# Two experts layers with a sequence mixing between them: the mixing's subtractions, buffers and step plan are changed

## The chip, the cores and the metric

The program runs on 1 core of one Trainium2 chip. The metric is the device time of one execution in microseconds, median of several runs.

## The reference

Two layers over x, 64 sequences of 64 tokens with 256 channels (4096 tokens), each layer in two residual branches behind a layer norm. The order is: attention over heads, then experts (16, the best 6 of each token, hidden width 176, and one shared expert), then the mixing, then experts again (64, best 8, hidden width 96). The mixing runs along each sequence (k are the normalised rows of x, v is the context; w and u are one number a channel):

```python
def step(carry, kv_t):
    p, q, o = carry
    kt, vt = kv_t
    no = jnp.maximum(o, u + kt)
    A = jnp.exp(o - no)
    E = jnp.exp(u + kt - no)
    y = (A * p + E * vt) / (A * q + E)
    no2 = jnp.maximum(w + o, kt)
    A2 = jnp.exp(w + o - no2)
    E2 = jnp.exp(kt - no2)
    return ((A2 * p + E2 * vt, A2 * q + E2, no2), y)
```

Then x becomes `x + tanh(gate) * y`, and the second experts follow on its norm.

## The kernel before

Tokens stand in 32 tiles of 128, in 8 groups of 4 tiles. The program is cut into stages that every engine ends together: A (projections), B (attention), G0 (shared expert, routing of the first experts), M (the first experts and, woven into them, the mixing and the routing of the second experts), H1 (the second experts), I1 (the last sums). The change lies in M.

**The first experts.** Tokens are sorted by expert into 208 tiles of 128 rows. Each engine's program is one list of 308 steps (`MIX_STEPS`), written out by hand; every engine works through it in order and meets the others by semaphores alone. At step j PE turns tile j's rows (`tr`, L1194), turns the hidden rows of tile j-3 (`turn`, L1202), makes the hidden layer of tile j-1 (`up`: a bias matmul L1208, then L1211) and the output of tile j-4 (`down`, L1221). ACT copies both turned blocks out in one go (`pair`, L1555), does the Silu of tile j-1 (`gate`, L1561) and scales the output of tile j-4 (`result`, L1567). DVE multiplies the hidden halves of tile j-1 (`hidden`, L2237). POOL scatters the output rows of tile j-5 with an indirect DMA (`store`, L882) from a ring of 13 buffers. SP brings in rows by four tiles, ring of 4. From step `sums_from(g)` on, the results of group g are read back by ACT's queue (`token_in`, which waits until all stores of that group have landed) and summed by DVE (`add_token`, L2249 to L2259).

**The mixing** is done for a unit: one group, one half of the channels, as a [128 channels x 8 sequences x 64 steps] tile; 16 units, each starting 12 steps after the one before (`MIX0` = 68), over one set of buffers (`w_k`, `w_o`, `w_a2`, `w_e2`, `w_q`, `w_l`, `w_y`). With p the step within a unit: PE turns the keys (p = 0, L1265), ACT copies them out (1), DVE finds the running maximum with two scans (2, L2326), PE makes two differences as matmuls with the identity and its negative `minus` (3 and 4), ACT takes their Exp (5), DVE scans the weights' sums (6), ACT takes Ln (7), PE makes a third difference of three terms (8), ACT two Tanh (9), DVE scans the values and mixes (10 and 11, L2366 to L2384), PE turns the result back (12, L1298), DVE adds it to x (13, L2390). One difference is:

```python
for i, a in enumerate(plus):
    pe.matmul(ps[:, bank, :], ident[:], a, start=(i == 0), stop=False)
return pe.matmul(ps[:, bank, :], minus[:], less, start=False, stop=True)
```

PSUM banks 6 and 7 serve all of the mixing and the second routing, so their matmuls also wait for one another's readers.

**The second routing** of group g runs over steps `ROUTE0` + 24g + p: statistics (2), their deviation by Ln and Exp on ACT (5), tails and scales on DVE (6; `row_tails` waits until the sends of group g-2 have landed, since two groups share a buffer), norm on ACT (7 and 8), turns and copies (9 to 11), logits (14, L1322), choices (15 to 19), ranks (20), slots (21 to 23, L1984). `key_deviations` and `keys_normalised` prepare a group's keys from six steps before its first unit. From `SEND0` + 24g on (step 116 for group 0), POOL sends the group's 32 row blocks to their slots (`send`, L848), 4 every 3 steps behind that step's `store`; before each group it waits until the group before has landed (`landed`) and until the slots are known. After step 308 the stages meet, and H1 starts: its first two buffers are the ones the sends read (`dispatched_from`), so its second batch of tiles waits for the last group's sends.

ACT loads a table whenever the next function is not in the one that is loaded (rows ACT_TABLE_LOAD).

## Time and profile before

| | us |
|---|---|
| median of 3 runs (2063.78 to 2072.36) | 2064.96 |
| the profiled execution | 2062.18 |
| its span, first to last instruction | 2060.5 |

| engine | busy us | share |
|---|---|---|
| PE (matmul) | 1701.9 | 83% |
| DVE | 1035.2 | 50% |
| ACT | 875.4 | 42% |
| POOL | 1036.2 | 50% |

The mean granted clock of PE is 0.912 of full speed. Busy time counts instructions as the profiler saw them; a wait that ends at another engine's semaphore is shown as idle with that engine's line behind it. The stretch from about 560 to 1530 us is stage M with the sends that end it.

### The profile page before, as it was taken

What the parts mean: (1) busy time and instruction counts of PE and PEld (TensorE: products, weight loads), DVE (VectorE), ACT (ScalarE), POOL (GpSimd) and SP (SyncE); (2) the same over time, 40 slices, a digit from 0 to 9 for tenths busy, and PEclk for the clock granted to TensorE, in tenths of its full rate; (3) what the DMA queues carried; (4) which work ended last, traced back from release to release, by engine and by line L of the source; (5) the groups of instructions that cost most, each with busy time, mean ns of one, the idle gap of its engine ahead of it and who ended that gap; (6) DMA issues with size and microseconds to landing.
All of it is one profiled execution on the core that took longest, in us unless ns stands there. A gap on an engine that the chain in (4) does not pass through costs nothing. (4 is left out here: it accounts for less than half of the span.)

```text
span 2060.5 us, 35469 instructions
## 1 busy us (share of the span) xinstructions
PE 1701.9 (83%) x9514; PEld 1255.4 (61%) x9514; DVE 1035.2 (50%) x3391; ACT 875.4 (42%) x2059; POOL 1036.2 (50%) x1023
## 2 busy tenths in 40 slices
PE   7989977877699999888888898565129999999992
PEld 3466655545377766666666666332129988888872
DVE  3132345666522334464646454554415567777774
ACT  3412222222144565655565555613115554555541
POOL 5040007577743332226565555635656666666662
PEclk9999997988899999999999999766559999999996
DMA  9836648973576765647574544652836678888884
GB/s 306 255 105 163 149 117 297 357 278 124 191 274 220 283 226 191 225 170 254 198 261 140 185 164 146 227 203 83 336 122 195 198 237 275 278 285 296 285 276 166
DMA packets 246480, 450.23 MB, mean 219 GB/s; under 512 B 92976, under 2 KB 175072, under 8 KB 243680
## 3 DMA queue, kind: packets, MB, share of 16 engines
q1 hardware_dynamic: 170736, 243.03, 37.0%
q0 software_dynamic: 47856, 147.81, 19.5%
q10 hardware_dynamic: 27712, 57.28, 8.2%
q8 instruction: 80, 1.31, 0.3%
q14 instruction: 96, 0.79, 0.1%
HBM read 282.46 MB, written 241.80 MB: 254 GB/s over the span
## 5 line engine op out<-in xcount | busy, mean ns | idle before, releaser
L882 POOL DMA_INDIRECT y_b<-h_y,h_ix x314 | 317.4, 1011 | 163.9 <-issue 119.0
L882 POOL DMA_INDIRECT y_a<-h_y,h_ix x208 | 209.6, 1008 | 340.8 <-ACT h_y L1567 306.2
L848 POOL DMA_INDIRECT xs_b<-h_x,slot_of x256 | 255.0, 996 | 149.9 <-issue 86.8
L1211 PE MATMUL ps<-w_all,h_pair 128*128 x832 | 291.1, 473 | 0.0
L1130 PE MATMUL ps<-w_all,h_xT 128*128 x1280 | 266.9, 332 | 0.0
L2237 DVE TENSOR_TENSOR h_h<-ps,h_sg 128x176 f32<-128x176 f32 x208 | 70.8, 341 | 356.6 <-ACT h_sg L1561 354.2
L848 POOL DMA_INDIRECT xs_a<-h_x,slot_of x192 | 190.2, 990 | 118.8 <-issue 57.9
L1221 PE MATMUL ps<-w_all,h_pair 89*128 (+1 forms) x832 | 218.6, 385 | 1.3 <-ACT h_pair L1555 1.3
L1130 PEld LDWEIGHTS ps<-w_all,h_xT 128*128 128x128 f32 x1280 | 203.7, 193 | 2.5 <-issue 1.8
L1510 ACT COPY h_xT<-ps 128x256 f32<-128x256 f32 x320 | 119.2, 373 | 199.3 <-PE ps L1123 199.3
L1147 PE MATMUL ps<-w_all,h_hT 96*128 x640 | 195.3, 386 | 3.0 <-DVE h_y L2170 1.0
L1221 PEld LDWEIGHTS ps<-w_all,h_pair 89*128 89x128 f32 (+1 forms) x832 | 161.2, 194 | 59.2 <-issue 5.2
L1211 PEld LDWEIGHTS ps<-w_all,h_pair 128*128 128x128 f32 x832 | 153.7, 196 | 49.8 <-issue 4.3
L1123 PE MATMUL ps<-ident,h_x 128*128 128x128 f32 x640 | 125.3, 277 | 60.5 <-DMA h_x<-xs_b 60.3
L1555 ACT COPY h_pair<-ps 128x512 f32<-128x512 f32 x211 | 123.6, 586 | 100.5 <-PE ps L1202 97.4
L2170 DVE TENSOR_SCALAR h_y<-ps,h_sum 128x256 f32<-128x256 f32 x314 | 149.5, 476 | 4.5 <-PE ps L1147 3.3
L1123 PEld LDWEIGHTS ps<-ident,h_x 128*128 128x128 f32 x640 | 89.6, 143 | 99.7 <-DMA h_x<-xs_b 54.7
L2163 DVE TENSOR_TENSOR h_h<-ps,h_sg 128x96 f32<-128x96 f32 x320 | 81.8, 256 | 130.6 <-ACT h_sg L1516 128.3
L1567 ACT ACTIVATE h_y<-ps,h_sum 128x256 f32<-128x256 f32 x208 | 98.7, 474 | 110.2 <-PE ps L1221 110.1
L1064 PE MATMUL ps<-h_y,e_w 128*128 128x512 f32 (+1 forms) x192 | 98.5, 667 | 38.4 <-DVE e_h L2053 38.0
L1147 PEld LDWEIGHTS ps<-w_all,h_hT 96*128 96x128 f32 x640 | 111.7, 192 | 12.0 <-issue 11.2
L1516 ACT ACTIVATE h_sg<-ps 128x96 f32<-128x96 f32 x320 | 80.4, 251 | 82.0 <-PE ps L1130 80.7
(292 smaller groups left out, 2902.7 us busy)
## 6 DMA issues: line engine op xcount, KB each, us to landing
xs_b<-void_d SPq DMA_DIRECT2D x40, 1128.0 KB, 7.4
h_x<-xs_b SPq DMA_DIRECT2D x80, 564.0 KB
h_c<-y_a ACTq DMA_DIRECT2D x28, 768.0 KB
xs_a<-void_d ACTq DMA_DIRECT2D x16, 1128.0 KB, 13.9
w_all<-in_exp SPq DMA_DIRECT2D x6, 2560.0 KB, 24.5
h_e<-xs_a SPq DMA_DIRECT2D x26, 564.0 KB, 4.2
h_x<-xs_a SPq DMA_DIRECT2D x26, 564.0 KB, 4.2
h_x<-y_b SPq DMA_DIRECT2D x28, 512.0 KB
```

Source lines behind the costliest of these rows:

```text
L848: pool.indirect_dma_start(xs_d[L.name], bass.IndirectOffsetOnAxis(ap=slot_of[:, g * GT + j, k:k + 1], axis=0), h_x[:, g % q["slots"], j, : ...
L882: pool.indirect_dma_start(y_d[L.name], bass.IndirectOffsetOnAxis(ap=h_l[L.name]["ix"][:, i % IX:i % IX + 1], axis=0), result_buffer(L, i), ...
L1064: m = pe.matmul(ps[0:w, 4 + 2 * (n % 2) + k, :], wt[:, c, P * q:P * q + w], e_xT[:, g % 2, c, :], start=(c == 0), stop=(c == KC - 1))
L1123: m = pe.transpose(ps[:, s % 2, c * P:(c + 1) * P], rows[:, s % HB, c * P:(c + 1) * P], ident[:])
L1130: m = pe.matmul(ps[:, 2 + s % 2, 0:2 * L.H], h_xT[:, s % 2, c, :], w_all[:, bass.ds(e * L.W + c * 2 * L.H, 2 * L.H)], start=(c == 0), stop ...
L1147: m = pe.matmul(ps[:, 6 + s % 2, 0:D], h_hT[0:w, s % 2, j, :], w_all[0:w, bass.ds(e * L.W + L.up0 + j * D, D)], start=(j == 0), stop=(j == ...
L1211: m = pe.matmul(out_, h_pair[:, i % 2, c * P:(c + 1) * P], w_all0[:, bass.ds(e * L0.W + c * 2 * L0.H, 2 * L0.H)], start=False, stop=(c == ...
L1221: m = pe.matmul(ps[:, 4 + i % 2, 0:D], h_pair[0:w, (i + 3) % 2, D + k * P:D + (k + 1) * P], w_all0[0:w, bass.ds(e * L0.W + L0.up0 + k * D, ...
L1510: act.copy(h_xT[:, s % 2].rearrange("p c n -> p (c n)"), ps[:, s % 2, 0:D])\
L1555: act.copy(h_pair[:, j % 2, :], ps[:, j % 2, :]).then_inc(q["t_ready"], 1)
L1567: act.activation(result_buffer(L0, i), ps[:, 4 + i % 2, 0:D], ACT.Copy, scale=h_l["a"]["sum"][:, i // HB % NB, i % HB, 0:1]).then_inc(q["y ...
L2170: dve.tensor_scalar(result_buffer(L, i), ps[:, 6 + s % 2, 0:D], h_sum[:, s // HB, s % HB, 0:1], None, ALU.mult)\
```

## The change

The three differences of a unit move from PE to DVE, as four `tensor_tensor` over [128 x 512] in place (two after the maximum, one before and one after the logarithm), and `minus` goes. ACT reads them from SBUF. Each channel half has its own `w_k`, `w_o`, `w_a`, `w_e`, `w_q`; `w_l`, `w_tau` and `w_y` are gone (Ln and Tanh are taken in place, the result goes over `w_a`). The two units of a group now start 3 steps apart, and groups 24 steps apart as before; the steps of the mixing are spread anew, the second routing is moved to `ROWS0`, and bank 6 serves the units, bank 7 the routing. Where several Ln and Exp come up in one step of ACT, one load of a table set that has both stands before them. In the tile pipeline, `up` and `gate` come two steps after `tr` instead of one, `turn` four, `down` and `result` six, `store` seven; PE does `up` and `down` ahead of `tr` and `turn`, ACT `gate` and `result` ahead of `pair`. Sums, loads of x and the last group's read-back move by two steps; `SEND0` is 112 (it was 116), `MIX_STEPS` 304. The core of the diff:

```diff
-UNIT_STEPS = 12
-GROUP_STEPS = KC * UNIT_STEPS
-MIX0 = 68
-ROUTE0 = MIX0 + GROUP_STEPS
-SEND0 = ROUTE0 + GROUP_STEPS
+GROUP_STEPS = 24
+STAGGER = 3
+MIX0 = 70
+KEYS0 = MIX0 - 6
+ROWS0 = MIX0 + 19
+SEND0 = MIX0 + 42
...
-                    w_k = s2("w_k", [P, GB, SEQ + 1])
...
-                    w_l = s2("w_l", [P, GB, SEQ + 1])
...
+                    w_k = [s2(f"w_k{c}", [P, GB, SEQ + 1]) for c in range(KC)]
...
+                    w_a = [s2(f"w_a{c}", [P, GB, SEQ + 1]) for c in range(KC)]
...
+        w_y = [w_a[c][:].rearrange("p b t -> p (b t)")[:, 0:GS] for c in range(KC)]
...
-            return MIX0 + UNIT_STEPS * u
+            return MIX0 + GROUP_STEPS * (u // KC) + STAGGER * (u % KC)
...
-                    if j == unit_from(KC * g + KC - 1) + 14:
+                    if j == unit_from(KC * g + KC - 1) + 16:
...
-                if j == L0.tiles + 4:
+                if j == L0.tiles + 6:
...
-                if 0 <= j - 5 < L0.tiles:
-                    store(L0, j - 5)
+                if 0 <= j - 7 < L0.tiles:
+                    store(L0, j - 7)
...
-                    pe.wait_ge(q["t_ready"], i + 1)
+                    if i >= 2:
+                        pe.wait_ge(q["h_done"], i - 1)
...
                 for j in range(MIX_STEPS):
+                    if 2 <= j < L0.tiles + 6:
+                        pe.wait_ge(q["t_ready"], j - 1)
+                    if 0 <= j - 2 < L0.tiles:
+                        up(j - 2, known[j - 2])
+                    if 0 <= j - 6 < L0.tiles:
+                        down(j - 6, known[j - 6])
                     if j < L0.tiles:
                         tr(j)
-                    if 0 <= j - 3 < L0.tiles:
-                        turn(j - 3)
-                    if 0 <= j - 1 < L0.tiles:
-                        up(j - 1, known[j - 1])
-                    elif L0.tiles < j <= L0.tiles + 3:
-                        pe.wait_ge(q["t_ready"], j)
+                    if 0 <= j - 4 < L0.tiles:
+                        turn(j - 4)
                     if j < L0.tiles and j % 4 == 0:
                         known += four_experts(pe, L0, j // 4)
-                    if 0 <= j - 4 < L0.tiles:
-                        down(j - 4, known[j - 4])
                     mixing(j)
...
-                if c == 1 and g:
-                    pe.wait_ge(wk_xT, KC * g)
+                if c == 1:
+                    pe.wait_ge(wk_k, u)
                 elif u:
-                    pe.wait_ge(wk_tau, 2 * u)
+                    pe.wait_ge(wk_yu, u)
...
-            def difference(bank, plus, less):
...
-            def decay_less(u):
...
-            def key_less(u):
...
+            def states_back(u):
+                c = u % KC
+                pe.wait_ge(wk_y, u + 1)
+                if c == 0:
+                    pe.wait_ge(wk_k, u + 2)
+                else:
                     pe.wait_ge(wk_yu, u)
...
-            def past_less_key(u):
...
+                    if g:
+                        pe.wait_ge(wk_ranked, g)
+                else:
+                    pe.wait_ge(wk_xT, KC * g + 1)
...
                 for u, p in units_at(j):
                     if p == 0:
                         keys_turned(u)
-                    elif p == 3:
-                        decay_less(u)
-                    elif p == 4:
-                        key_less(u)
+                    elif p == 14:
+                        states_back(u)
+                for g, p in rows_at(j):
+                    if p == 6:
+                        rows_turned(g, 0)
                     elif p == 8:
-                        past_less_key(u)
-                    elif p == 12:
-                        states_back(u)
-                g, p = divmod(j - ROUTE0, GROUP_STEPS)
-                if 0 <= g < NG:
-                    if p in (9, 10):
-                        rows_turned(g, p - 9)
-                    elif p == 14:
+                        rows_turned(g, 1)
+                    elif p == 10:
                         second_logits(g)
-                    elif p == 20:
-                        if g + 1 < NG:
-                            pe.wait_ge(wk_exp, 2 * (KC * (g + 1) + 2))
+                    elif p == 15:
                         ranks(L1, g)
...
+                    if j >= 2:
+                        act.wait_ge(q["u_done"], min(j - 1, L0.tiles))
+                    if j >= 4:
+                        act.wait_ge(q["ht_done"], j - 3)
+                    if j >= 6:
+                        act.wait_ge(q["d_done"], j - 5)
...
-                    if j < L0.tiles + 3:
+                    if 0 <= j - 2 < L0.tiles:
+                        gate(j - 2)
+                    if 0 <= j - 6 < L0.tiles:
+                        result(j - 6)
+                    if j < L0.tiles + 4:
                         pair(j)
-                    if 0 <= j - 1 < L0.tiles:
-                        gate(j - 1)
-                    if 0 <= j - 4 < L0.tiles:
-                        result(j - 4)
...
+                a, e = w_a[c][:, :, 1:SEQ + 1], w_e[c][:, :, 1:SEQ + 1]
+                act.wait_ge(wk_t, u + 1)
+                act.activation(a, a, ACT.Exp, bias=w_wu[:, c:c + 1]).then_inc(wk_exp, 1)
+                act.activation(e, e, ACT.Exp).then_inc(wk_exp, 1)
...
-                act.activation(w_l[:], w_q[:], ACT.Ln).then_inc(wk_ln, 1)
+                act.activation(w_q[u % KC][:], w_q[u % KC][:], ACT.Ln).then_inc(wk_ln, 1)
...
+                d, t = w_k[c][:, :, 1:SEQ + 1], w_o[c][:, :, 1:SEQ + 1]
+                act.wait_ge(wk_less, u + 1)
+                act.activation(t, d, ACT.Tanh, bias=w_half[:, c:c + 1], scale=0.5).then_inc(wk_tau, 1)
+                act.drain()
+                act.activation(d, d, ACT.Tanh, bias=w_half[:, KC + c:KC + c + 1], scale=0.5).then_inc(wk_tau, 1)
...
+                units, rows, (kg, kp) = units_at(j), rows_at(j), keys_at(j)
+                for u, p in units:
                     if p == 1:
                         keys_out(u)
+                    elif p == 9:
+                        shares(u)
+                for g, p in rows:
+                    if p in (4, 5):
+                        rows_normalised(g, p - 4)
+                    elif p in (7, 9):
+                        rows_out(g, (p - 7) // 2)
+                if kp in (4, 5):
+                    keys_normalised(kg, kp - 4)
+                if any(p in (4, 7) for u, p in units) or any(p in (1, 12) for g, p in rows) or kp == 2:
+                    act.preload_act_table_set("natural_log_exp_and_others")
+                for u, p in units:
+                    if p == 4:
                         decays(u)
                     elif p == 7:
                         logarithms(u)
+                if kp == 2:
+                    key_deviations(kg)
+                for g, p in rows:
                     if p == 1:
                         row_deviations(g)
+                    elif p == 12:
                         exponentials_of(L1, g)
...
-                    if 0 <= j - 1 < L0.tiles:
-                        hidden(j - 1)
+                    if 0 <= j - 3 < L0.tiles:
+                        hidden(j - 3)
...
             def largest(u):
+                c = u % KC
+                k, o = w_k[c], w_o[c]
                 dve.drain()
                 dve.wait_ge(wk_k, u + 1)
-                in_halves(w_o, w_dec[:, u % KC], w_k, ALU.add, ALU.max).then_inc(wk_t, 1)
+                in_halves(o, w_dec[:, c], k, ALU.add, ALU.max)
+                dve.drain()
+                dve.tensor_tensor(w_a[c][:, :, 1:SEQ + 1], o[:, :, 0:SEQ], o[:, :, 1:SEQ + 1], ALU.subtract)
+                dve.tensor_tensor(w_e[c][:, :, 1:SEQ + 1], k[:, :, 1:SEQ + 1], o[:, :, 1:SEQ + 1], ALU.subtract)\
+                   .then_inc(wk_t, 1)
+            def past_less_key(u):
+                k, o = w_k[u % KC], w_o[u % KC]
+                dve.drain()
+                dve.tensor_tensor(k[:, :, 1:SEQ + 1], o[:, :, 0:SEQ], k[:, :, 1:SEQ + 1], ALU.subtract)
...
+            def past_weighted(u):
+                k, q = w_k[u % KC], w_q[u % KC]
+                dve.drain()
+                dve.wait_ge(wk_ln, u + 1)
+                dve.tensor_tensor(k[:, :, 1:SEQ + 1], k[:, :, 1:SEQ + 1], q[:, :, 0:SEQ], ALU.add).then_inc(wk_less, 1)
...
                     if p == 2:
                         largest(u)
+                    elif p == 3:
+                        past_less_key(u)
                     elif p == 6:
                         weight_sums(u)
+                    elif p == 8:
+                        past_weighted(u)
                     elif p == 10:
                         kept(u)
+                    elif p == 12:
                         mixed(u)
+                    elif p == 15:
                         residual(u)
+                if j == KEYS0 + GROUP_STEPS * (NG - 1) - 1:
                     last_choices_added()
+                g, p = keys_at(j)
+                if p == 0:
+                    moments_from_stats(part_of(g), wk_var)
+                elif p == 3:
+                    key_scales(g)
+                for g, p in rows_at(j):
                     if p == 0:
                         dve.drain()
                         stats_of(g)
                         moments_from_stats(part_of(g), g_var)
+                    elif p == 2:
                         row_tails(g)
                         row_scales(g)
+                    elif p == 11:
                         less_largest(L1, g)
+                    elif p == 13:
                         second_choices(g)
+                    elif p == 16:
                         second_weights(g)
+                    elif p in (19, 21, 22):
+                        slots_of(L1, g, ((19, 21, 22).index(p),))
```

## Rows read from the trace of the kernel before

**Rows 1.** Busy time by stretch: engine busy (count), then PEclk, DMA share, GB/s

```profile
600.00:700.00 100.00, 100.00 (x494) 77.52 (x493) 24.32 (x92) 49.74 (x114) 36.70 (x38) 1.00 0.68 243
1000.00:1100.00 100.00, 87.75 (x408) 63.43 (x409) 53.86 (x185) 60.95 (x118) 57.50 (x58) 0.97 0.62 220
1400.00:1500.00 100.00, 36.88 (x130) 23.99 (x130) 49.46 (x189) 22.75 (x39) 61.44 (x63) 0.57 0.57 212
```

**Rows 2.** Timeline, two successive tiles without mixing: start, us, engine, line

```profile
...
706.94 0.31 PE L1208 MATMUL ps<-b_row,b_sel 128*128 128x352 bf16 x1
...
709.58 0.31 PE L1208 MATMUL ps<-b_row,b_sel 128*128 128x352 bf16 x1
```

**Rows 3.** Timeline of PE, mixing steps

```profile
...
1024.31 1.11 PE L1298 MATMUL ps<-ident,w_y 128*128 128x128 f32 x4 [3.41 <-DVEq L2384]
...
1034.76 1.02 PE L1270 MATMUL ps<-w_o,ident 128*128 128x512 f32 x2
...
1036.48 0.38 PE L1194 MATMUL ps<-ident,h_e 128*128 128x128 f32 x2
...
1037.07 1.35 PE L1211 MATMUL ps<-w_all,h_pair 128*128 x4
...
1050.59 0.32 PE L1208 MATMUL ps<-b_row,b_sel 128*128 128x352 bf16 x1 [3.88 <-ACT h_pair L1555]
1050.75 1.89 PE L1211 MATMUL ps<-w_all,h_pair 128*128 x4
```

**Rows 4.** Waits of PE, 742 to 1300: total us, times, longest

```profile
PE ps L1298 <- DVEq L2384: 29.5, 11, 3.7
PE ps L1208 <- ACT h_pair L1555: 29.2, 17, 3.9
```

**Rows 5.** Timeline of ACT, table loads of one step and its return

```profile
...
1044.25 1.28 ACT L1650 ACT_TABLE_LOAD   x1
...
1046.73 1.28 ACT L1614 ACT_TABLE_LOAD   x1
...
1048.29 1.28 ACT L1616 ACT_TABLE_LOAD   x1
...
1050.28 1.28 ACT L1561 ACT_TABLE_LOAD   x1
```

**Rows 6.** POOL's sends: group of the page, then starts (line's own view)

```profile
L848 POOL DMA_INDIRECT xs_b<-h_x,slot_of x256 | 255.0, 996 | 149.9 <-issue 86.8
...
L848 POOL DMA_INDIRECT xs_b<-h_x,slot_of x256: 965/971/1437, 928.6 to 1528.3; - x128
```

**Rows 7.** Timeline of POOL: group boundaries, last send, first store after

```profile
...
1315.33 1.18 POOL L848 DMA_INDIRECT xs_b<-h_x,slot_of  x1 [2.84 <-issue]
...
1488.81 0.96 POOL L848 DMA_INDIRECT xs_b<-h_x,slot_of  x1 [5.14 <-issue]
...
1528.31 0.97 POOL L848 DMA_INDIRECT xs_b<-h_x,slot_of  x1 [0.30 <-issue]
1539.62 0.97 POOL L882 DMA_INDIRECT y_b<-s_b,h_ix  x1 [10.34 <-DVE s_b L2170]
```

**Rows 8.** Waits of DVE, 742 to 1300: total us, times, longest

```profile
DVE h_h L2237 <- ACT h_sg L1561: 231.5, 96, 8.1
```

**Rows 9.** Groups of DVE lines, 700 to 1560: busy us, mean ns

```profile
L2249 DVE TENSOR_TENSOR h_c<-h_c 128x384 f32<-128x384 f32 x54 | 27.6, 553 | 0.6
L2252 DVE TENSOR_TENSOR h_c<-h_c 128x256 f32<-128x256 f32 x54 | 23.0, 426 | 4.6
```

**Rows 10.** Unit start, unit end, slots: first and last start (lines' own views)

```profile
L1265 PE MATMUL ps<-ident,w_n x64: 270/418/421, 742.3 to 1413.8; 128*128 128x128 f32 x64
...
L2390 DVE SCALAR_TENSOR_TENSOR xg<-ps,tgate,xg x16: 742/746/751, 791.8 to 1442.8; 128x512 f32<-128x512 f32 x16
...
L1984 DVE TENSOR_SCALAR slot_of<-r_sl x16: 181/182/403, 309.3 to 1469.8; 128x32 int32<-128x32 f32 x16
```

**Rows 11.** The bias matmul of a tile: first and last start

```profile
L1208 PE MATMUL ps<-b_row,b_sel x208: 312/313/501, 562.4 to 1294.4; 128*128 128x352 bf16 x104
```

More of the change, by code:

```diff
@@ L46 @@
 SUM_ROOM = 8
+SUM_ROOM0 = 10
 YR = {"a": 13, "b": YB}
-IX = 24
+IX = 32
 FAR = 4096
@@ L262, in flamingo @@
                     e_g1 = s2("e_g1", [P, KC, L1.E])
-                    minus = s2("minus", [P, P])
                     w_wu = s2("w_wu", [P, 2 * KC])
@@ L744, in mixing_loads @@
                     sp.dma_start(k_a[:], y_of[NG - 1, :, :, 0:L0.K * D]).then_inc(k_in, 16)
-                if j == L0.tiles + 5:
+                if j == L0.tiles + 7:
                     sp.wait_ge(lay["a"]["d_done"], L0.tiles)
@@ L1247, in last_choices_summed @@
                 pe.wait_ge(k_in, 16)
-                pe.wait_ge(lay["a"]["t_ready"], L0.tiles + 3)
+                pe.wait_ge(lay["a"]["t_ready"], L0.tiles + 4)
                 for h in range(2):
@@ L1266, in keys_turned @@
                 m.then_inc(wk_tr, 1)
[L1268 to L1296 removed]
+            def states_back(u):
[4 more added lines that the diff above has]
+                else:
+                    pe.wait_ge(wk_yu, u)
                 for j in range(GT):
[L1298 to L1299 removed]
+                    m = pe.transpose(ps[:, bank0, j * P:(j + 1) * P], w_y[c][:, j * P:(j + 1) * P], ident[:])
                 m.then_inc(wk_yt, 1)
@@ L2331, in prepared @@
             def prepared():
-                dve.memset(w_k[:, :, 0:1], LOW)
-                dve.memset(w_a2[:, :, 0:1], 0.0)
-                dve.memset(w_e2[:, :, 0:1], 1.0)
-                dve.memset(w_y[:], 1.0)
+                for c in range(KC):
+                    dve.memset(w_k[c][:, :, 0:1], LOW)
+                    dve.memset(w_a[c][:, :, 0:1], 0.0)
+                    dve.memset(w_e[c][:, :, 0:1], 1.0)
+                ones_ = w_q[0][:, :, 1:SEQ + 1]
+                dve.memset(ones_, 1.0)
                 dve.wait_ge(wk_in, 48)
```

169 lines of the change are left out of this document (46 added, 123 removed).

## The prediction, made before the change was run

> **What bounds the kernel now.** I read the busy time by stretch first. Ahead of the mixing PE is busy all the time [rows 1], and two tiles follow each other at 2.64 us [rows 2]: PE sets the pace. In the mixing it is busy 88%, and in the tail of stage M, where no tiles are left, 37% [rows 1]; there POOL is the busiest engine. The 208 tiles begin at 562.4 us and their last bias matmul at 1294.4 [rows 11].
>
> POOL shows what the stage costs. Its sends begin at 928.6 [rows 6], those of the fifth group at 1315.3, and the last one ends at 1529.3 [rows 7]. H1's first store follows at 1539.6, and it waited for DVE's first result of H1, not for POOL: H1's second batch cannot be loaded before the last sends have landed. So everything after moves with the end of the sends. I cut the time into three: up to the first send, four groups during the tiles, the last four groups. From 928.6 to 1315.3 lie four groups of 96.7 us each. 24 bare tiles would take 24 x 2.64 = 63.4, so the mixing costs 33.3 us a group.
>
> Where they go: a difference of two terms takes 1.72 us of PE (from 1034.76 to 1036.48, [rows 3]), 0.86 a term. A unit has seven terms, a group 14: **12.0 us**. PE's waits are 58.7 us in the 558 us of the window [rows 4], or **10.2** a group, about half for DVE's mixing result ahead of the turn-back in the very next step (3.41 in [rows 3]) and half for ACT's `pair` (3.88). The latter is ACT behind its tables: one step loads three of them, 1.28 us each, and the next `gate` a fourth [rows 5]. The remaining 11 are turns, logits, ranks, and slow matmuls after a wait (1.89 us against 1.35 for the four of `up` behind its bias, [rows 3]).
>
> **The change part by part.**
> *Differences to DVE.* PE loses 12.0 us a group. DVE gains eight operations of 128x512. Its operations on 384 and 256 columns take 553 and 426 ns [rows 9], so 512 take 553 + 127 = 680 ns; 553 is the lower bound, 746 (a 512-column operation out of PSUM, [rows 10]) the upper. That is 5.4 us a group (4.4 to 6.0). DVE waits 231.5 of 558 us for `gate` [rows 8]; it is occupied at most 58.5% of 96.7 = 56.6 us a group, afterwards 62.
>
> *Unit buffers per half, stagger of 3.* No unit waits for the buffers of the one before, and the turn-back comes two steps after the mixing instead of one; its wait (5 us a group) should go. What comes late instead is DVE's work: two units run side by side, and with the token sums (steps 6 to 17 after a group's start) and the choices and slots of the group before (steps 6 to 17 too) nearly all of it falls into the 15 steps 5 to 19. The other nine hold little but tile work; a step with tile work and token sums costs 24.3 us of DVE per 37.9 tiles, 0.64 us [rows 1, 2], so nine hold 6 us, and the 15 hold 56, or 3.7 us a step. PE needs 74.5 us a group (96.7 - 12.0 - 10.2), with its slow matmuls in it, 3.1 a step; for the nine light steps I take 2.9, between that and 2.64. So a group lasts 56 + 9 x 2.9 = **82 us**.
>
> *One load for Ln and Exp.* The step with four loads keeps two, which saves 2.6 us there. ACT is busy 61% [rows 1], 59 us a group, and falls to about 56 of 82: no bound. In the tail Tanh and Ln/Exp alternate, and loads there are covered by POOL, as below. Price: nothing beyond the waits already counted; if that cover is gone, 1.28 a load.
>
> *Longer tile pipeline.* Every PE step now begins with a wait for `pair` of two steps ago; all of the step, `down` and `tr` included, is queued behind it, and `store` and ACT's `result` wait for it. It asks for ACT's work to be done one whole step later than it ends, so a hiccup of ACT up to about a tile's 2.64 us is covered; beyond it PE stands. Without mixing PE has no wait to lose [rows 1]: no gain, and the two steps of flush, at most 5.3 us, lie beside the tail's sends. SP's loads of x, its store of x, the read-back and the weights behind it move by two steps; tiles are loaded four batches ahead, which covers it. `store` moves with `result`, so ring and `token_in` keep their margins in steps.
>
> *POOL.* A send or store takes 0.996 plus 0.30 between [rows 6, 7], 1.30. A group of 24 stores and 32 sends needs 72.6, and 2.84 at the group's boundary [rows 7]: 75.4, just below DVE's 82. `row_tails` now comes four steps after the sends it waits for (it was seven), so POOL cannot fall back more than about 8 us before DVE stands behind it.
>
> *The tail.* The last four groups need 128 x 1.296 + 3 x 5.14 (boundaries without tiles, [rows 7]) = 181.3 us, against 214.0 before: 32.7 to gain if slots are always there. Before, the last unit took 29 us (1413.8 to 1442.8) and its slots another 27 (1469.8) [rows 10]. Step 214 falls at about 1232 by the sum below. Two pairs fully side by side give slots at 1232 + 29 + 29 + 27 = 1317, four units in a row at 1375; POOL reaches its last group at about 1364. So the cost is 0 to 11; I take 4.7, as the units overlap at least in part, and gain 28.
>
> **The sum.** First part: step 70 at 562.4 + 70 x 2.64 = 747.2; 24 steps without second routing at PE's 3.1 = 74.4; 18 at 82/24 = 3.42, 61.5; first send at 883.1 (step 112) instead of 928.6: **-45.5**. Second: 4 x 82 = 328, and since sends start four steps earlier and stores two later, seven stores still lie between the fifth group's sends, 7 x 1.3 = 9.1; 337.1 against 386.7: **-49.6**. Third: **-28**. Together -123. The profiled execution took 2062.2, so 1939; the median of the runs is 2.8 above it, which gives **1942 us**.
>
> **The rivals.**
> (1) *POOL's floor.* DVE's crowd is smoothed by the steps around it, and POOL (75.4) and PE (74.5) set 76 a group, 3.17 a step. First part 747.2 + 24 x 2.9 + 18 x 3.17 = 873.9 (-54.7), second 304 + 9.1 (-73.6), third -32.7: -161, **1904**. For it: DVE has nine light steps in which to catch up. Against: PE runs at most about a step and a half ahead of DVE's `hidden`.
> (2) *A coupled pipeline.* DVE, POOL and ACT take turns in holding PE, 90 us a group (3.75 a step): -32 (24 steps at 3.4), -17.6, -15: **2000**. For it: three engines are over two thirds full.
> (3) *Slower: hand-overs between neighbouring steps.* Five times a unit one engine's mixing work feeds another's one or two steps on (keys to scans, sums to Ln, Ln to DVE, DVE to Tanh, Tanh to scans), ten a group. If each held PE by w, slow matmuls included, a group took 74.5 + 10w. By the three terms, with 28 in the tail, the gain is 587 - 5.75 x group, so it decides from a group of 102, w = 2.8. The mean wait for `pair` before was 1.72 and 0.54 of slow matmuls, 2.3; the longest 3.9 + 0.5 [rows 3, 4]. At w = 3.3, 107.5 a group: +31, **2096**. Against it: the hand-overs lie in a pipeline with a step more of room, and DVE waits over 40% of its time [rows 8].
> (4) *DVE shuts POOL out.* POOL's sends took 965 to 1437 ns, with a mean of 996 [rows 6], beside DVE operations with two SBUF inputs, such as those of [rows 9]; so far little is lost. If POOL stood for each of the 56 new ones after the first send, 56 x 0.68 = 38 us: **1980**. The Trainium skill, "SBUF — State Buffer", section "SBUF: two separate sides", has such a rule: the port pair that VectorE and GpSimd share is locked by one for a whole instruction, also by a VectorE operation with two SBUF inputs against a GpSimd operation that reads SBUF, and the other blocks fully. The trace agrees only in part: the mean is 31 ns above the shortest.
> (5) *The tables are not shared*, each Ln or Exp still loading its own: ACT keeps its 59 us, below 82, and pays by hiccups: 8 us, **1950**.
>
> **How the numbers follow.** Forecast 0.62, (1) 0.15, (2) 0.13, (3) 0.05, (4) 0.03, (5) 0.02. The range takes in (1), at the edge (2), and the bounds of DVE's operations (1.6 us a group, 9 in all): 1897 to 2002. Only rival (3) is on the slow side, so slower 0.05; 0.02 for a coupling between (2) and (3) that ends within 0.5% (some 10 us, about what a measurement of this kernel can tell from no change); faster 0.93.
>
> **What would show it.** The bare tiles still at 2.64; the first send near 883 and groups 82 apart; no matmul with `minus`, DVE's differences near 0.68 us; the turn-back without its wait; three loads in one step of ACT gone; sends without slot waits in the tail and 41.5 us a group; H1 as long as before from the last send on (533 us). I am wrong if the groups lie over 90 apart, if PE waits longer for `pair` than before, or if the last sends wait for slots by tens of us.

## The result, and the profile after

The kernel after took 1944.68 us (median; 1941.03 to 1945.43) beside 2066.09 for the kernel before: ratio 0.9404, 95% interval 0.938 to 0.9429, some 121 us less. The forecast was 1942. The profiled execution has a span of 1943.6, 116.9 below the 2060.5 of before. Cut at the same three places as in the prediction:

| us, profiled executions | before | forecast | after |
|---|---|---|---|
| start of the first send | 928.6 | 883.1 | 886.0 |
| from there, a group (four of them) | 96.7 | 82 | 83.8 |
| the last four groups of sends | 214.0 | 186.0 + 9.1 of stores | 178.9 + 7.8 of stores |
| from the last send's end on | 531.2 | 533 | 535.8 |

The timeline of POOL after, at its group boundaries (start, duration, line; in brackets the idle time before it and what ended it), answers to [rows 7]:

```profile
886.04 0.97 POOL L857 DMA_INDIRECT xs_b<-h_x,slot_of  x1 [2.93 <-ACT h_y L1543]
...
969.47 0.97 POOL L857 DMA_INDIRECT xs_b<-h_x,slot_of  x1 [1.09 <-DVE slot_of L1958]
...
1221.12 0.97 POOL L857 DMA_INDIRECT xs_b<-h_x,slot_of  x1 [3.61 <-issue]
...
1270.07 0.97 POOL L857 DMA_INDIRECT xs_b<-h_x,slot_of  x1 [0.30 <-issue]
1277.37 0.97 POOL L857 DMA_INDIRECT xs_b<-h_x,slot_of  x1 [6.33 <-DMA xs_b<-h_x,slot_of]
...
1321.41 0.97 POOL L857 DMA_INDIRECT xs_b<-h_x,slot_of  x1 [2.35 <-DMA xs_b<-h_x,slot_of]
...
1367.28 0.96 POOL L857 DMA_INDIRECT xs_b<-h_x,slot_of  x1 [5.29 <-DMA xs_b<-h_x,slot_of]
...
1406.81 0.97 POOL L857 DMA_INDIRECT xs_b<-h_x,slot_of  x1 [0.31 <-issue]
1418.15 0.97 POOL L891 DMA_INDIRECT y_b<-s_b,h_ix  x1 [10.38 <-DVE s_b L2144]
```

Four groups take 1221.12 - 886.04 = 335.1. In the tail POOL sends without a gap but for three boundaries, 6.33 + 2.35 + 5.29 = 14.0, which the profile puts down to the landing of the group before. The fifth group, with six late stores between its sends (7.8 us with their gaps), takes 49.9 from its first send to its end (1271.0), the others 40.5 to 41.7.

The slots of a group set when its sends begin, by the rows of DVE that write them:

```profile
1219.78 0.18 DVE L1958 TENSOR_SCALAR slot_of<-r_sl 128x32 int32<-128x32 f32 x1
1275.76 0.18 DVE L1958 TENSOR_SCALAR slot_of<-r_sl 128x32 int32<-128x32 f32 x1
1320.34 0.18 DVE L1958 TENSOR_SCALAR slot_of<-r_sl 128x32 int32<-128x32 f32 x1
```

Sends follow at 1221.12, 1277.37 and 1321.41, 1.3, 1.6 and 1.1 us later; so at most about 1 us each of the 6.33 and the 2.35 above is landing beyond what the slots allowed. The last group's slots came at 1347.9, long before its sends: its 5.29 is landing alone. The busy time by stretch (PE, PEld, DVE, ACT, POOL; then the granted clock) answers to [rows 1]; the last row is the four groups of sends under tiles:

```profile
600.00:700.00 100.00, 100.00 (x495) 77.47 (x494) 23.20 (x93) 52.17 (x114) 36.57 (x39) 1.00 0.69 248
1000.00:1100.00 100.00, 86.34 (x446) 64.82 (x444) 69.94 (x225) 68.83 (x133) 68.59 (x68) 1.00 0.64 220
1230.00:1330.00 100.00, 36.13 (x142) 23.78 (x140) 72.61 (x233) 45.21 (x69) 70.85 (x70) 0.57 0.69 257
886.00:1221.10 335.10, 292.12 (x1464) 217.84 (x1465) 231.90 (x766) 217.23 (x429) 226.95 (x224) 0.98 0.64 221
```

The same row of the kernel before, for its four groups:

```profile
928.60:1315.30 386.70, 335.58 (x1535) 240.14 (x1533) 210.16 (x719) 227.57 (x434) 226.57 (x224) 0.95 0.54 186
```

PE's waits before, in the same stretch (total us, times, longest; [rows 4] has a longer stretch):

```profile
PE ps L1298 <- DVEq L2384: 25.0, 8, 5.6
PE ps L1208 <- ACT h_pair L1555: 21.6, 11, 3.9
```

PE's waits after, in its four groups, answer to [rows 4]:

```profile
PE ps L1218 <- DVE h_h L2211: 31.5, 24, 2.2
PE ps L1218 <- ACT h_pair L1531: 10.3, 14, 1.1
```

A group can be read as PE's busy time plus its waits. Before: 335.58 / 4 = 83.9 busy and 49.4 / 4 = 12.4 waiting (all of PE's waits of the stretch), 96.3 of 96.7. After: 73.0 and 42.4 / 4 = 10.6, 83.6 of 83.8. PE lost 10.9 us of matmuls a group. Its waits shrank by only 1.8: the turn-back's (25.0) is gone and `pair`'s fell by half, but a new one stands at the head of the step, for DVE's `hidden` of two tiles ago (31.5).

The new differences, by DVE's groups of lines (880 to 1420; busy, mean ns):

```profile
L2329 DVE TENSOR_TENSOR w_a<-w_o 128x512 f32<-128x512 f32 x12 | 8.3, 692 | 0.9
L2330 DVE TENSOR_TENSOR w_e<-w_k,w_o 128x512 f32<-128x512 f32 x12 | 8.2, 684 | 0.0
```

ACT's groups of lines in the four groups have 32 table loads, 8 a group (it had 11):

```profile
L1657 ACT ACT_TABLE_LOAD x16 | 20.5, 1283 | 0.3
L1537 ACT ACT_TABLE_LOAD x16 | 20.5, 1283 | 0.4
```

One step of ACT's timeline, where [rows 5] had four loads:

```profile
975.69 0.59 ACT L1531 COPY h_pair<-ps 128x512 f32<-128x512 f32 x1
976.29 1.28 ACT L1657 ACT_TABLE_LOAD   x1
977.59 0.21 ACT L1584 ACTIVATE rstd<-mean_v 128x4 f32<-128x4 f32 x1
...
978.46 1.28 ACT L1537 ACT_TABLE_LOAD   x1
```

The crowd of DVE shows in the bias matmuls of four steps, in PE's timeline:

```profile
999.41 0.31 PE L1218 MATMUL ps<-b_row,b_sel 128*128 128x352 bf16 x1
...
1017.97 0.32 PE L1218 MATMUL ps<-b_row,b_sel 128*128 128x352 bf16 x1 [2.00 <-DVE h_h L2211]
...
1056.41 0.31 PE L1218 MATMUL ps<-b_row,b_sel 128*128 128x352 bf16 x1
...
1083.08 0.31 PE L1218 MATMUL ps<-b_row,b_sel 128*128 128x352 bf16 x1
```

and in the busy time of the two stretches between the first, third and fourth of them:

```profile
999.41:1056.41 57.00, 45.31 (x236) 33.41 (x234) 47.56 (x155) 34.68 (x65) 38.21 (x37) 1.00 0.66 233
1056.41:1083.08 26.67, 26.06 (x136) 20.06 (x133) 10.30 (x37) 19.61 (x44) 18.84 (x21) 1.00 0.61 194
```

These are the 15 heavy steps (57.0 us) and the nine light ones (26.7) of a group; the other groups differ by up to 0.3.

### The profile page after: what moved, and what is told of

It is laid out like the page before. It is cut to its first block and busy times, and to the rows that moved or that the text cites. A ratio compares the mean times of both kernels' runs of the same rounds, so it can differ in the third digit from the quotient of the medians.

```text
span 1943.6 us, 35512 instructions
## 1 busy us (share of the span) xinstructions
PE 1587.3 (82%) x9290; PEld 1199.2 (62%) x9290; DVE 1075.9 (55%) x3471; ACT 859.6 (44%) x2040; POOL 1038.9 (53%) x1023
## 5 line engine op out<-in xcount | busy, mean ns | idle before, releaser
L891 POOL DMA_INDIRECT y_b<-h_y,h_ix x314 | 318.0, 1013 | 167.4 <-issue 116.9
L857 POOL DMA_INDIRECT xs_b<-h_x,slot_of x256 | 257.8, 1007 | 102.3 <-issue 78.3
L1156 PE MATMUL ps<-w_all,h_hT 96*128 x640 | 195.8, 387 | 3.5 <-issue 1.4
L2211 DVE TENSOR_TENSOR h_h<-ps,h_sg 128x176 f32<-128x176 f32 x208 | 70.2, 338 | 208.5 <-PE ps L1211 163.3
L1221 PEld LDWEIGHTS ps<-w_all,h_pair 128*128 128x128 f32 x832 | 148.7, 192 | 50.0 <-issue 3.5
L2137 DVE TENSOR_TENSOR h_h<-ps,h_sg 128x96 f32<-128x96 f32 x320 | 81.6, 255 | 132.0 <-ACT h_sg L1492 128.8
L1537 ACT ACTIVATE h_sg<-ps 128x176 f32<-128x176 f32 x208 | 66.4, 319 | 144.0 <-PE ps L1221 138.8
```

What stands on the lines that cost most here:

```text
L857: pool.indirect_dma_start(xs_d[L.name], bass.IndirectOffsetOnAxis(ap=slot_of[:, g * GT + j, k:k + 1], axis=0), h_x[:, g % q["slots"], j, : ...
L891: pool.indirect_dma_start(y_d[L.name], bass.IndirectOffsetOnAxis(ap=h_l[L.name]["ix"][:, i % IX:i % IX + 1], axis=0), result_buffer(L, i), ...
L1156: m = pe.matmul(ps[:, 6 + s % 2, 0:D], h_hT[0:w, s % 2, j, :], w_all[0:w, bass.ds(e * L.W + L.up0 + j * D, D)], start=(j == 0), stop=(j == ...
L1221: m = pe.matmul(out_, h_pair[:, i % 2, c * P:(c + 1) * P], w_all0[:, bass.ds(e * L0.W + c * 2 * L0.H, 2 * L0.H)], start=False, stop=(c == ...
```

## The experiments

Two theories stood against each other. The forecast's own says that PE's saved matmuls and DVE's 15 crowded steps set a group, and that ACT has room. Theory D in the recorded expectations of the runs that start with `b_`, and of `a_short_pipe`, says that in these dense steps ACT, PE and DVE wait for each other in turn, so that work of each costs time there. (The first four runs, `a_own_tables`, `a_more_dve`, `a_more_pe` and `a_stagger8`, were expected earlier; their theory D is still the forecast's own, DVE's crowd of 57 us a group. T and F stand for other readings and are told there.) First the parts of the change one by one in the kernel before, then taken out of the kernel after, then added work, then two ideas for a better order. The columns are read as in the table above (a tail with the late stores in it); busy and waits are PE's, a group, in the run's own four groups. Beside the runs from the second row on (but not after) the kernel before took 2069.84 to 2070.5, so differences between two of them are best taken by the ratios.

| run | median us | ratio (95%) | first send | group | busy + waits | tail |
|---|---|---|---|---|---|---|
| before | 2066.09 | 1 | 928.6 | 96.7 | 83.9 + 12.4 | 214.0 |
| `b_diff_on_dve` | 2005.54 | 0.9699 (0.9661 to 0.9737) | 910.4 | 90.2 | 73.0 + 16.8 | 191.3 |
| `b_shared_tables` | 2049.48 | 0.9893 (0.9859 to 0.9926) | 923.8 | 94.9 | 84.7 + 9.7 | 207.5 |
| `b_long_pipe` | 2061.46 | 0.9958 (0.9935 to 0.9981) | 925.2 | 96.4 | 84.5 + 11.5 | 212.9 |
| `b_three_parts` | 1974.94 | 0.9537 (0.9505 to 0.9568) | 899.8 | 86.2 | 72.9 + 12.9 | 190.5 |
| after | 1944.68 | 0.9404 (0.938 to 0.9429) | 886.0 | 83.8 | 73.0 + 10.6 | 186.7 |
| `a_own_tables` | 1991.27 | 0.9617 (0.9593 to 0.9641) | 895.6 | 90.8 | 75.5 + 15.2 | 194.4 |
| `a_short_pipe` | 1955.58 | 0.9443 (0.9412 to 0.9474) | 890.8 | 85.1 | 73.9 + 11.3 | 181.8 |
| `a_more_dve` | 1988.47 | 0.9607 (0.9584 to 0.963) | 893.7 | 89.8 | 75.6 + 14.1 | 195.8 |
| `a_more_pe` | 1983.44 | 0.958 (0.9557 to 0.9604) | 899.0 | 90.0 | 83.3 + 6.6 | 186.6 |
| `a_stagger8` | 1955.33 | 0.9443 (0.942 to 0.9467) | 895.0 | 81.6 | 71.0 + 9.5 | 198.3 |
| `a_late_landed` | 1941.37 | 0.9363 (0.9329 to 0.9396) | 884.1 | 83.9 | 73.0 + 10.8 | 181.4 |
| `a_two_staggers` | 1943.70 | 0.9395 (0.9373 to 0.9417) | 898.9 | 81.4 | 70.2 + 11.2 | 182.5 |
| `a_two_staggers_late` | 1929.51 | 0.9329 (0.9305 to 0.9353) | 893.7 | 81.6 | 70.4 + 11.2 | 169.8 |

**One part at a time, in the kernel before.** The differences alone:

```diff
-                in_halves(w_o, w_dec[:, u % KC], w_k, ALU.add, ALU.max).then_inc(wk_t, 1)
+                in_halves(w_o, w_dec[:, u % KC], w_k, ALU.add, ALU.max)
+                dve.drain()
+                dve.tensor_tensor(w_a2[:, :, 1:SEQ + 1], w_o[:, :, 0:SEQ], w_o[:, :, 1:SEQ + 1], ALU.subtract)
+                dve.tensor_tensor(w_e2[:, :, 1:SEQ + 1], w_k[:, :, 1:SEQ + 1], w_o[:, :, 1:SEQ + 1], ALU.subtract)\
+                   .then_inc(wk_t, 1)
...
-                    elif p == 3:
-                        decay_less(u)
-                    elif p == 4:
-                        key_less(u)
-                    elif p == 8:
-                        past_less_key(u)
...
```

> The kernel before with the three differences of a unit moved from PE to DVE, in place, and nothing else: one set of unit buffers, units 12 steps apart, tables and tile pipeline as before. The prediction's step (PE loses 12.0 us a group, DVE gains 5.4 and waits over 40% of its time): some 10 us a group, 16 at the start, 40 in four groups: 2000 to 2020. Theory D with the weights that the two runs with added work gave (a microsecond of PE costs a group 0.6, one of DVE 1.1): -7.2 + 5.9, a little over 1 us a group, and a few us in the tail: 2060 (2045 to 2068).

2005.54, 64.7 us less than the 2070.26 beside it: where the prediction's step put it, and theory D's weights fall. But the time does not lie where that step had it. PE's waits in the four groups:

```profile
PE ps L1208 <- ACT h_pair L1544: 26.5, 15, 4.0
PE ps L1298 <- DVEq L2386: 23.8, 8, 4.3
PE ps L1043 <- DVE r_m L1896: 11.9, 4, 3.0
```

Of the saved 10.9 us of matmuls 4.5 came back as waits: the turn-back's and `pair`'s stayed, and the ranks now wait for DVE. So a group gained 6.5, not 10 (25.9 in four, where 40 were expected). The start gained 18.2, and the tail, 214.0 to 191.3, gained 22.7 although one unit still runs behind the other there. POOL waits there for slots, at two boundaries, and both waits are shorter; the first of them before, then in this run:

```profile
1385.88 0.96 POOL L848 DMA_INDIRECT xs_b<-h_x,slot_of  x1 [28.77 <-DVE slot_of L1984]
1331.55 0.96 POOL L848 DMA_INDIRECT xs_b<-h_x,slot_of  x1 [18.53 <-DVE slot_of L1971]
```

The other fell from 15.13 to 2.39, and the 23.0 us together are about the tail's gain. (Behind the last send the profiled run takes 9.1 us longer than that of before.)

The shared tables alone, and the longer tile pipeline alone:

```diff
+                    act.preload_act_table_set("natural_log_exp_and_others")
```

> The kernel before, with the joint table of Ln and Exp loaded ahead of every Ln and Exp of the routing, and nothing else changed: three loads fewer of 1.28 us each a group. Theory D (in these steps ACT, PE and DVE wait for each other in turn, so a microsecond of ACT in the crowded steps costs PE more than one): PE loses its longest waits for pair, about 4.7 us of a group of 96.7, and the tail about 10, so -23 to -37 with some 6 groups: 2028 us (2015 to 2040). Rival, the tables were worth 8 us as the fifth rival of the prediction had it, the rest of the kernel before hiding them: 2060 or more.

```diff
-                    if 0 <= j - 1 < L0.tiles:
-                        up(j - 1, known[j - 1])
+                    if 2 <= j < L0.tiles + 6:
+                        pe.wait_ge(q["t_ready"], j - 1)
+                    if 0 <= j - 2 < L0.tiles:
+                        up(j - 2, known[j - 2])
...
```

> The kernel before with the longer tile pipeline alone (gate two tiles after pair, pair's wait at the head of the step, hidden three steps behind, the stage two steps longer). Theory D: a hiccup of ACT is covered for most of a step, so PE's wait for pair (29 us in four groups and more) shrinks, some 4.5 us a group over 5.5 groups, and the mixing starts two steps later, +5: 2045 us (2030 to 2060). Rival, PE's waits only move to another place, since the differences and the turn-back still hold PE in the same steps: 2066 to 2071.

Both came out between the two theories: 2049.48 (some 21 us) and 2061.46 (some 9). With shared tables PE's waits for `pair` halve:

```profile
PE ps L1298 <- DVEq L2388: 23.9, 8, 4.7
PE ps L1208 <- ACT h_pair L1555: 10.6, 11, 1.2
```

The 2.75 us a group that are gone from that wait shorten the group by 1.8. Then the three together, over the old single set of buffers:

> The kernel before with three of the four parts: differences on DVE, shared tables, the longer tile pipeline; one set of unit buffers and units 12 steps apart stay. If the three parts hold nearly all of the gain, the buffers and the new order of the steps are worth little: 1945 to 1965. If the parts only pay together with the buffers (the tables were worth 46 us with them and 20 without), their sum by the single runs, some 40 to 60 us: 2010 to 2030.

1974.94 lies between the two, too, and it is close to a plain sum: 64.7 + 20.6 + 8.6 = 93.9 us by the single runs, 95.3 together. What is left to the kernel after, 28 to 30 us by ratios and medians, belongs, by difference, to the buffers for each half, the PSUM bank for each use and the new order of the steps; no run tells these apart. The table says where: the first send 13.8 us earlier, 2.4 a group (9.6 in four), 3.8 in the tail. The 13.8 come with the earlier step: sends begin at 112, here at 118, since this kernel starts its mixing at 70 too. These six steps take 25.8 us here (868.9 to 894.7); not all of it is won, as the kernel after reaches step 112 only at 882.8.

**Parts taken out of the kernel after.** The joint table load away:

```diff
-                if any(p in (4, 7) for u, p in units) or any(p in (1, 12) for g, p in rows) or kp == 2:
-                    act.preload_act_table_set("natural_log_exp_and_others")
```

> The changed kernel without the shared load: each Ln and Exp gets its own table. Theory D (VectorE's crowd sets 57 of a group's 84 us, PE the other 27): the step with both deviations goes from one load to four, which the longer pipeline covers in part, and it lies among the steps that PE sets: 3 to 4 us a group, 1955 to 1970 us in all, first send within 5 us of 886. Theory T (the gain of the change is mostly PE's waits for ACT's tables): half of the gain goes back, about 2005 us. If the longer pipeline covers all of it: 1945 to 1950.

1991.27, 44 to 47 us slower (by ratios and medians), between the 1955 to 1970 of the one theory and the 2005 of the other, and over twice the 21 that shared tables brought to the kernel before. There they save three loads a group (11 to 8, 3.85 us of ACT); here four (12 to 8, 5.1 us): three in the step with the two deviations, and one where, with units 3 steps apart, Ln of one and Exp of the other fall into the same step. A group grew by 7.0. PE's waits:

```profile
PE ps L1218 <- ACT h_pair L1531: 39.6, 21, 4.3
PE ps L1218 <- DVE h_h L2209: 21.2, 17, 2.0
```

These waits are 4.6 us a group longer than those of the kernel after, and the row of the four groups has a second part:

```profile
895.60:1258.70 363.10, 301.87 (x1464) 225.09 (x1465) 231.97 (x767) 238.44 (x445) 226.43 (x225) 0.94 0.59 204
```

The same 1464 matmuls take 2.4 us a group more, at a granted clock of 0.94 in place of 0.98. The long waits for `pair` are back at two places of each group: some 4.3 us behind the step with four loads for the two deviations, and some 3.0 behind the one with Ln and Exp of both units. After one of the former PE runs at a granted clock of 0.50 (two rows of PE's timeline, then the busy time of the stretch):

```profile
1003.07 0.47 PE L1218 MATMUL ps<-b_row,b_sel 128*128 128x352 bf16 x1 [4.32 <-ACT h_pair L1531]
1003.34 2.57 PE L1221 MATMUL ps<-w_all,h_pair 128*128 x4
1003.07:1008.26 5.19, 5.19 (x14) 3.63 (x15) 0.50 (x2) 2.50 (x6) 3.97 (x5) 0.50 0.64 238
```

In the kernel after, the four matmuls of `up`, 2.57 us here, take 1.35 to 1.45 in the steps from 999.4 to 1062.

The short tile pipeline again:

```diff
-                    if 0 <= j - 2 < L0.tiles:
-                        up(j - 2, known[j - 2])
+                    if 0 <= j - 1 < L0.tiles:
+                        up(j - 1, known[j - 1])
...
```

> The kernel after with the short tile pipeline of the kernel before (gate one tile after pair, hidden one step behind, the wait for pair at the end of the step), and the rest as it is. Theory D: the crowded steps need the longer pipeline, a group takes some 4 us more, 88 instead of 83.8, over 5.5 groups: 1968 us (1955 to 1985). Rival, with the differences gone from PE and the tables shared the short pipeline suffices: 1945, groups at 84.

1955.58: 8 us slower than the kernel after by the ratios, 11 by the medians, 5.8 by the profiled spans; a group grew by 1.3, not 4, and no wait of 4 us came back. It is worth about what it was in the kernel before.

**Work added to the kernel after** (results that nobody uses): four operations of DVE a unit, as many as the change moved there, and 14 matmuls of 512 columns a group on PE, as many as it took away.

```diff
+                for _ in range(4):
+                    dve.drain()
+                    dve.tensor_tensor(w_a[u % KC][:, :, 1:SEQ + 1], w_e[u % KC][:, :, 0:SEQ], w_dec[:, u % KC, :, 0:SEQ], ALU.add)
```

> The changed kernel with four more subtractions' worth of DVE work a unit (results thrown away) ahead of the last difference, steps 8 and 11 of a group, inside the crowded steps: 8 x 0.68 and their drains, about 6 us a group. Theory D: a group goes from 83.8 to about 89.5, 1970 to 1980 us in all. Theory F (POOL and PE are the floor, at 76 to 84 a group, DVE has room): under 8 us in all, 1945 to 1953.

```diff
+                    for u, p in units_at(i + 2):
+                        for _ in range({3: 2, 4: 2, 8: 3}.get(p, 0)):
+                            pe.matmul(ps[:, 2 + i % 2, :], ident[:], w_all0[:, 0:512], start=True, stop=True)
```

> The changed kernel with 14 matmuls of 512 columns a group (0.86 us each, results thrown away, 12.0 us) ahead of the hidden layer in the six steps where the mixing's matmuls were. Theory D: PE waits 10.5 us a group for hidden rows and pairs; the 3.4 us that fall into light steps cost their price, of the 8.6 in crowded steps most is hidden: 4 to 8 us a group, 1968 to 1990 us. If PE sets the pace everywhere: 12 us a group, 2005 to 2015. If PE has room everywhere: 1945 to 1950.

1988.47, a group at 89.8 as DVE's crowd has it (89.5) and the whole 8 us above its 1980, and 1983.44, within its 1968 to 1990. The row of the four groups, of the run with more DVE:

```profile
893.70:1253.00 359.30, 302.20 (x1464) 225.84 (x1465) 252.56 (x798) 217.47 (x429) 227.78 (x224) 0.93 0.60 206
```

and of the run with more PE:

```profile
899.00:1259.00 360.00, 333.13 (x1576) 236.35 (x1577) 233.34 (x766) 219.82 (x430) 226.54 (x224) 0.99 0.61 208
```

DVE's 5.2 us a group ((252.56 - 231.90) / 4) cost 6.0, a little more than their length; 2.5 of it is PE's own matmuls, slower at a clock of 0.93. PE's 10.3 cost 6.2, as 4.0 us of its waits vanish under them. That is the 0.6 us for each us of PE that the differences gave in the kernel before (6.5 for 10.9), where DVE's 4.8 us more a group look as if they cost nothing; that wasn't tried by itself. So in the mixing of the kernel after no engine is the bound alone: DVE's work and ACT's loads (7.0 for 5.1) cost their length or more, PE's some six tenths. In the tail more DVE cost 9.1 us, more PE nothing (there are no tiles).

**Other orders of the steps.** Units 8 steps apart instead of 3:

```diff
-STAGGER = 3
+STAGGER = 8
...
-ROWS0 = MIX0 + 19
-SEND0 = MIX0 + 42
+ROWS0 = MIX0 + 24
+SEND0 = MIX0 + 47
```

> The changed kernel with the second unit of a group 8 steps behind the first instead of 3, the second routing and the sends 5 steps later. Nothing is left out; DVE's work lies over all 24 steps instead of 15. Theory D: a group falls to what PE and POOL need, 76 to 79 us; the first send comes 5 steps (some 12 to 16 us) later; 1918 to 1932 us in all. Theory F: a group stays at 84 and all comes later: 1950 to 1958.

1955.33, 8 to 11 us slower, not the 1918 to 1932 of DVE's crowd: a group fell by 2.2 only, the first send came 9 us later, and the tail took 198.3, 11.6 more, since the second unit and the routing of the tail's groups come later (the send at 1286.16, below, waits 21 us for its slots). At the first boundary the slots came at 976.3, and POOL, by its timeline, still stood for 6.1 us, which leaves the landing of the group before:

```profile
977.56 0.97 POOL L891 DMA_INDIRECT y_a<-h_y,h_ix  x1 [0.30 <-issue]
984.63 1.37 POOL L857 DMA_INDIRECT xs_b<-h_x,slot_of  x1 [6.10 <-issue]
...
1286.16 0.96 POOL L857 DMA_INDIRECT xs_b<-h_x,slot_of  x1 [21.04 <-DVE slot_of L1958]
```

So the wait for landing was moved, in the kernel after, behind the first eight steps of sends (some ten sends) from ahead of them:

```diff
+                if n == 8 and g:
+                    landed(L1, g - 1)
...
-                    if g:
-                        landed(L1, g - 1)
```

> The kernel after, in which POOL waits for the landing of the stores of the group before after the first ten or so sends of a group instead of ahead of the first. What waits there is 2 to 3 us at each of the boundaries. If slots set when the sends of a group begin (they begin within 0.6 us of the slots in six of seven groups), only the last group gains: about 1940 (1936 to 1945). If POOL's own time sets the groups, 2 to 4 us at each boundary: 1910 to 1930.

1941.37, as expected where slots set the start; the intervals of this run and of the kernel after overlap, so it is no measured gain alone. Its last send ends 6.7 us earlier (1401.1), and H1 takes 5.0 longer. At the last boundary POOL goes on without a wait, and at the two before it now waits for slots, 5.2 and 3.0 us.

Eight steps while there are tiles, three in the tail; then that with the late wait:

```diff
-            return MIX0 + GROUP_STEPS * (u // KC) + STAGGER * (u % KC)
+            return MIX0 + GROUP_STEPS * (u // KC) + (STAGGER if u // KC < EARLY else STAGGER1) * (u % KC)
```

> The kernel after with two staggers: the units of a group begin 8 steps apart while there are tiles beside them (groups 0 to 4, with rows and sends 5 steps later), and 3 apart as now in the tail (groups 5 to 7). If the run with 8 steps everywhere lost its gain only by routing the tail's groups late: groups at 81.6, the tail at 187 to 190: about 1935 us (1930 to 1942). If the crowd of units at the seam costs as much, 1945 or more.

> The same with two staggers, and POOL waiting for the landing of the stores of the group before after the first ten or so sends of a group. If with 8 steps POOL is what sets a group (its sends, stores and a boundary wait of 5 to 6 us), the groups go to 77 and the tail loses a few us at each boundary: about 1908 us (1900 to 1920). If the slots set them also there, no better than the two staggers alone, 1935.

1943.70 and 1929.51. The first has the expected groups (81.4) and a shorter tail than expected (182.5, not 187 to 190), but its first send comes 12.9 later, which eats up the 9.7 won in four groups and most of the 4.2 in the tail; so it misses its 1930 to 1942 and is no faster than the kernel after. The second is the best kernel of the study, 15 us below the kernel after, its interval (to 0.9353) wholly under that one's; but the groups stayed at 81.6 where 77 were expected, and it lies between its two expectations, 1908 and 1935. POOL, which no longer waits for landing ahead of a group's sends, runs from group to group in its timeline:

```profile
974.55 0.97 POOL L861 DMA_INDIRECT xs_b<-h_x,slot_of  x1 [0.30 <-issue]
...
1134.22 0.97 POOL L861 DMA_INDIRECT xs_b<-h_x,slot_of  x1 [0.30 <-issue]
...
1388.88 0.97 POOL L861 DMA_INDIRECT xs_b<-h_x,slot_of  x1 [0.30 <-issue]
```

Two groups in 159.7 are 79.8 each, and in that time PE is busy 143.33 of 159.8, 71.7 a group or 90%, and POOL 115.65, 72%. The group with the change from one spacing to the other takes 85.8 (1134.2 to 1220.0); one wait of PE of 9.0 us for the keys' norm stands there. The tail, 1220.0 to 1389.8, is down to 169.8.

## Why the prediction was right, and where not

**The start** came out to the microsecond: the tiles began 3.1 us later than in [rows 11] (565.5), and the first send at 886.0 is 320.5 behind that; the forecast had 883.1 - 562.4 = 320.7. That it is so near is luck. By the bias matmuls at the head of steps 70, 94 and 112 (743.6, 816.5, 882.8) it is 178.1 + 72.9 + 66.3, and 3.2 more until POOL sends, where the forecast had 184.8 + 74.4 + 61.5. It counted 70 tiles up to step 70, but `up` now comes two steps after `tr`, so they are 68; and the 18 steps to the send take 3.7 us each, not 3.42, as 13 of them are heavy ones.

**Differences to DVE.** PE lost 10.9 us a group where 12.0 were forecast, and an operation of DVE takes 692 ns (forecast 680, bounds 553 and 746). That this part alone is worth tens of us was right (65 us). Where it pays was not: of its gain 22.7 us lie in the tail, where the forecast had credited the side-by-side units. In the tail the way from PE to DVE and back is the path itself, since one unit follows the other ([rows 10]'s 29 us of a unit are 24.1 in that run, 1352.3 to 1376.4).

**Waits of PE.** The forecast took 10.2 us a group of waits as gone and gave 7.5 back through DVE's crowd. Measured were 12.4 before, by a stretch of whole groups, and 10.6 after. The turn-back's wait went as said. What is late next was named too: DVE in its 15 steps, 57.0 us against 56, and nine light steps at 26.7 against 26.1. But the two halves of that count were off and made up for each other. DVE's work in the light steps is 10.3 us busy, not 6, and in the crowd it is busy 47.6 of 57.0 and waits 5.8. So it is not shut in there as the step supposed, and the runs with added work show that PE's and ACT's work counts as well. The mechanism is nearer to rival (2), three engines that wait in turn, at a size between it and the forecast: 83.8, with 82 and 90.

**Tables.** This is the step that failed. The prediction put "nothing beyond the waits already counted" on them and 8 us on their absence (rival 5). Alone they bring 21 us, and without them the kernel after loses 44 to 47 (1991.27, where rival (5) had 1950). The term was sized by the 2.6 us that one step saves. What was missed is that in a crowded step ACT's hiccup holds PE too (4.32 us in the row above), and that the matmuls after it ran at a clock of 0.50. As the prediction's time counted them in through the waits, the sum did not show the error. The Trainium skill, "ScalarE: Activation LUTs", section "What ACT_TABLE_LOAD costs", gives 2.66 us for a switch, 1.28 for the load and the rest for a drain. The trace agrees with the load (1283 ns) and not with the sum: the load that starts at 976.29 is followed by an activation at 977.59, 1.30 later, and the copy before it ends at 976.28.

**The longer tile pipeline** was put at no gain where nothing waits and not priced elsewhere; it is worth 9 us in the kernel before and 6 to 11 in the one after.

**POOL and the tail.** The forecast had 181.3 us at POOL's pace and 4.7 for slots; measured 178.9 without the late stores, as a send takes 1.27 with its gap, and 7.8 for these stores, six of them (forecast seven, 9.1). The three boundaries took 14.0 in all, where the forecast had 15.4 for landing and 4.7 for slots. The two are not added up: at two boundaries the slots come about 1 us before the landing, and with the landing out of the way (`a_late_landed`) they alone still hold POOL there for 5.2 and 3.0.

**Rivals.** (3) is out: no group lies above 91.7 in any run of the new order, and it needed 102. (4) is out as well, and with it the rule of the Trainium skill ("SBUF — State Buffer", section "SBUF: two separate sides") for these sends: they took 1007 ns in the mean, 11 more than in [rows 6], and 1009 in the run with twice the new DVE operations; 11 ns x 256 is 2.8 us, not 38. (1) is what the last run approaches with 79.8 a group; there PE is busy 90% and POOL 72%, so PE is the likelier floor, but that was not tried.

The sum: -42.6 for the start, -43.9 for four groups and the late stores, -35.0 for the tail, +4.6 behind the last send; -116.9 between the two profiled spans. The forecast had -45.5, -49.6, -28 and nothing, -123. The tail's 7.0 more made up for most of what the start and the groups fell short, 2.9 and 5.7: that the total is 3 us from the forecast is partly luck.

## What to carry to other kernels

Read a pipelined stretch as busy time plus waits of the engine that paces it, and do so again after each part: of the work taken from it only six tenths were won here, the rest came back as waits; single parts of this change were worth 9 to 65 us in the old order, and one of them, 21 there, was worth 44 to 47 in the crowded new one. Where neighbours hand work on within a step, do not price an off-path engine's hiccup at its share of idle time: 3.85 us of table loads a group cost 1.8 in the old order, and 5.1 cost 7.0 in the crowded one. And ask which part pays in the tail, where there is nothing to hide behind: moving the differences gained 22.7 us there, and a wait moved behind the first sends gained 15 together with a looser order that alone gained nothing.

## What the runs showed of the hardware that was not expected

Waits cost PE twice. Its matmuls of `up`, by the groups of lines in the four groups, in the kernel after:

```profile
L1221 PE MATMUL ps<-w_all,h_pair 128*128 x385 | 136.5, 478 | 0.0
```

and the same 385 in the run with more DVE work:

```profile
L1221 PE MATMUL ps<-w_all,h_pair 128*128 x385 | 143.4, 498 | 0.0
```

They take 498 ns instead of 478, at a granted clock of 0.93 instead of 0.98 over the stretch; 1.00 would be all of it at 2.4 GHz, 0.50 all at 1.2. In the tail, where PE is busy 36%, the clock stands at 0.57. The part from the last send on took 531.2 us before and 535.6 to 543.2 in the other runs with the same H1; why, no run tells, and it stays open.
